# Graph layer: term rows in two float32r parts, a fourth selected column in every fourth pair, two one-hot buffers

**Profiler page.** The page is one execution under the profiler, slowest core; times in us unless marked ns, Lnnn a source line. Parts: engine busy times, 40 slices in busy tenths (PEclk is TensorE's granted clock), DMA queues, the critical chain, the costliest instruction groups (busy, mean ns, idle before and its releaser), DMA issues.

```text
span 3394.0 us, 50502 instructions
## 1 busy us (share of the span) xinstructions
PE 3143.3 (93%) x14306; PEld 2377.7 (70%) x14306; DVE 2536.5 (75%) x4366; ACT 748.6 (22%) x1058; POOL 2533.3 (75%) x2651
## 2 busy tenths in 40 slices
PE   2699999999999999999999999999999999999996
PEld 1477777777777777676777777777776777777774
DVE  8387887887887777777777777776777777777776
ACT  5022222222222222222222222222222222222221
POOL 6777777777777777777777777777777777777774
PEclk9799999999999999999999999999999999999998
DMA  5623333333333333333333333333333333333331
GB/s 129 158 70 81 81 80 77 79 79 81 80 77 81 75 78 70 76 73 74 72 74 77 71 76 71 76 76 70 76 73 74 74 74 75 69 78 72 75 70 33
DMA packets 239673, 263.56 MB, mean 78 GB/s; under 512 B 80044, under 2 KB 193310, under 8 KB 233072
## 3 DMA queue, kind: packets, MB, share of 16 engines
q10 hardware_dynamic: 20790, 103.55, 12.3%
q1 hardware_dynamic: 134330, 115.08, 11.2%
q0 software_dynamic: 84352, 43.18, 10.5%
HBM read 250.01 MB, written 11.62 MB: 77 GB/s over the span
## 4 chain that ended last, share of the span: by engine, by line
POOL 46%; PE 29%; issue 15%; DVE 4%; DMA 3%; SPq 2%; POOLq 1%; DVEq 0%; ACT 0%
POOL feat L517 46%; PE ps_spare L608 16%; PE ps_hid L617 3%; PE ps_hid L619 3%; DMA feat<-h_rows,idx 2%; PE ps_picked L649 2%; PE ps_val L628 2%; PE ps_feat L575 1%; SPq L336 1%; PE ps_val L638 1%; DVE feat_t L919 1%; DVE sel_tmp L994 0%; POOLq L505 0%; SPq L303 0%; DVE best L1033 0%
## 5 line engine op out<-in xcount | busy, mean ns | idle before, releaser
L517 POOL DMA_INDIRECT feat<-h_rows,idx x2620 | 2516.5, 960 | 817.4 <-issue 790.2
L608 PE MATMUL ps_spare<-table,key_hot 128*128 128x448 f32 x8456 | 1942.7, 385 | 31.0 <-DVE key_hot L983 25.0
L608 PEld LDWEIGHTS ps_spare<-table,key_hot 128*128 128x128 f32 x8456 | 1616.0, 193 | 266.1 <-issue 127.6
L1033 DVE TENSOR_TENSOR best<-ps_picked,best 32x64 f32 x1612 | 356.1, 221 | 565.9 <-PE ps_picked L649 376.9
L983 DVE TENSOR_TENSOR key_hot<-key_ring,ps_iota 128x896 fp32r<-128x896 f32 x604 | 650.7, 1078 | 30.4 <-DMA key_ring<-key_rows 30.4
L617 PE MATMUL ps_hid<-feat_t,w_blk 128*128 128x512 f32 x806 | 432.7, 618 | 0.0
L994 DVE SCALAR_TENSOR_TENSOR sel_tmp<-off_place,offset,ps_spare 128x448 f32<-128x448 f32 x604 | 407.4, 675 | 12.3 <-PE ps_spare L608 9.3
L619 PE MATMUL ps_hid<-edge_hot,dst_rows 128*128 128x512 f32 x806 | 411.6, 592 | 0.0
L1001 DVE TENSOR_REDUCE feat<-sel_tmp 128x32 f32<-128x448 f32 x604 | 374.5, 620 | 20.8
L758 ACT ACTIVATE hidden<-ps_hid,b_col 128x1024 f32<-128x1024 f32 x202 | 225.4, 1116 | 606.3 <-PE ps_hid L619 606.3
L770 ACT CAST ends<-ps_val 128x512 fp32r<-128x512 f32 x202 | 118.2, 585 | 1020.7 <-PE ps_val L638 1015.7
(11 more groups left out here) (122 smaller groups left out, 770.8 us busy)
## 6 DMA issues: line engine op xcount, KB each, us to landing
dst_rows<-loc_rows ACTq DMA_DIRECT2D x98, 512.0 KB
feat_t<-attr_rows_in ACTq DMA_DIRECT2D x98, 512.0 KB
feat<-h_rows,idx POOLq DMA_INDIRECT x2620
key_ring<-key_rows SPq DMA_DIRECT2D x101, 384.0 KB, 3.4
dst_rows<-term_rows SPq DMA_DIRECT2D x404, 64.0 KB
dst_rows<-keep_rows SPq DMA_DIRECT2D x100, 256.0 KB
term_rows<-best SPq DMA_DIRECT2D x3, 1792.0 KB
idx<-src_cols_in SPq DMA_DIRECT2D x51, 32.0 KB
```

What stands on the lines that cost most here:

```text
L517: nc.gpsimd.indirect_dma_start(feat[:, slot, k, :], None, h_dram, bass.IndirectOffsetOnAxis(ap=idx[:, c % IDX, k:k + 1].bitcast(U32), axis=0),
L608: mm = pe.matmul(ps_sel[j % 2], key_hot[:, j % HOTS, g, :], table[half][:, g, :], start=(g == 0 and half == 0), stop=(g == SG - 1 and half ...
L1033: mm = nc.vector.tensor_tensor(col, ps_picked[D * q:D * q + D, to:to + WIN], col, ALU.max)
```

**Old kernel.**

| what | value |
|---|---|
| median of 3 runs | 3399.03 us (3394.15 to 3399.92) |
| the profiled execution | 3395.84 us, span 3394.0 us |
| mean granted TensorE clock | 0.976 |
| PE busy | 3143.3 us (93%) |
| PEld busy | 2377.7 us (70%) |
| DVE busy | 2536.5 us (75%) |
| ACT busy | 748.6 us (22%) |
| POOL busy | 2533.3 us (75%) |
| gathers (L517) | 2620, 960 ns each, 817.4 us idle before them |
| selection products (L608) | 8456, 604 selected columns |

**Computes.**

```python
def _L0_gnn_ref(x, edge_index, edge_attr, W1, b1, W2, b2):
    rol, col = (edge_index[0], edge_index[1])
    e_feat = jnp.concatenate([x[rol], x[col], edge_attr], axis=-1)
    h = jax.nn.relu(e_feat @ W1 + b1)
    v = h @ W2 + b2
    x_cand = jax.ops.segment_max(v, col, num_segments=num_nodes)
    return jnp.maximum(x_cand, x[:, -v.shape[-1]:])

h = jnp.maximum(_layernorm(x, axis=-1), 0.0)
x = x + _L0_gnn_ref(h, edge_index, edge_attr_32, L0_gnn_W1, L0_gnn_b1, L0_gnn_W2, L0_gnn_b2)
```

**Change tried.**

- In every fourth pair four columns are selected and 12 of its 16 columns are gathered instead of 13; the other three pairs of four keep three selected columns and 13 gathers. `columns(v)` counts the columns selected before pair v.
- `edge_hot` is float32r. The term rows are split: ScalarE copies them into a float32r tile, VectorE subtracts that from the rows into a second one, and the term product becomes two float32r products.
- The one-hots of keys have two buffers instead of four.
- TensorE selects the columns in another order: two before the step's end as before, and one or two in its middle, on either side of the second layer's products.
- `falls`, a tile of the prologue, gets room of its own, in bfloat16, and the load of x for the residual sum moves from the prologue to behind the last selection.

```diff
-SEL = 3
-HOTS = 4
+SEL = (3, 3, 3, 4)
+SPAN = len(SEL)
+HOTS = 2
+def columns(v):
+    return sum(SEL) * (v // SPAN) + sum(SEL[:v % SPAN])
...
-        edge_hot = sb("edge_hot", [P, 2, 4 * P])
+        edge_hot = sb("edge_hot", [P, 2, 4 * P], F32R)
+        term_half = [sb(f"term_half{n}", [P, 2, P], F32R) for n in range(2)]
...
         def gathered(c):
-            return COLS - 1 - c % TWO
+            return COLS - (SEL[c // TWO % SPAN] + c % TWO) // TWO
...
             def first_layer(i, v):
                 pe.wait_ge(S["edge_hot_ready"], i * UP + v + 1)
+                pe.wait_ge(S["term_split"], i * UP + v + 1)
                 pe.wait_ge(S["feat_t_ready"], i * UP + v + 1)
                 for c in range(wide(i, v)):
...
-                    mm = pe.matmul(ps_hid[:, c, :], term_ring[:, slot, :], edge_hot[:, c, :],
-                                   start=False, stop=True, skip_group_check=True)
+                    for half in range(2):
+                        mm = pe.matmul(ps_hid[:, c, :], term_half[half][:, c, :], edge_hot[:, c, :],
+                                       start=False, stop=half == 1, skip_group_check=True)
...
             def step(i, v):
-                ahead = [j for j in range(SEL * v + 2 * SEL - 1, SEL * v + 3 * SEL - 1) if is_column(i, j)]
+                mid = [j for j in range(columns(v + 1) + 2, columns(v + 2)) if is_column(i, j)]
+                ahead = [j for j in range(columns(v + 2), columns(v + 2) + 2) if is_column(i, j)]
                 if later(i, v - 1):
                     turn_ends(i, v - 2)
                 turn_features(i, v)
-                for j in ahead[0:1]:
+                for j in mid[0:1]:
                     select(i, j)
                 if later(i, v - 1):
                     pick_ends(i, v - 2)
                 if later(i, v):
                     second_layer(i, v - 1)
+                for j in mid[1:2]:
+                    select(i, j)
                 first_layer(i, v)
-                for j in ahead[1:3]:
+                for j in ahead:
                     select(i, j)
...
+            def round_terms(i, v):
+                n, slot = wide(i, v), TWO * v % RING
+                if v % 2 == 0:
+                    act.wait_ge(s_aux[v // 2 % 2], i * (2 * AUX) + (v // 4 * AUX + AUX))
+                nc.scalar.copy(term_half[0][:, 0:n, :], term_ring[:, slot:slot + n, :]).then_inc(S["term_hi_ready"], 1)
...
             def step(i, v):
                 if later(i, v):
                     rectify(i, v - 1)
+                round_terms(i, v)
                 if later(i, v - 1):
                     take_ends(i, v - 2)
...
+            def split_terms(i, v):
+                n, slot = wide(i, v), TWO * v % RING
+                dve.wait_ge(S["term_hi_ready"], i * UP + v + 1)
+                nc.vector.tensor_tensor(term_half[1][:, 0:n, :], term_ring[:, slot:slot + n, :],
+                                        term_half[0][:, 0:n, :].bitcast(F32), ALU.subtract
+                                        ).then_inc(S["term_split"], 1)
...
             def step(i, v):
-                ahead = [j for j in range(SEL * v + SEL, SEL * v + 2 * SEL) if is_column(i, j)]
+                ahead = [j for j in range(columns(v + 1), columns(v + 2)) if is_column(i, j)]
                 if later(i, v - 1):
                     scan(i, v - 2)
                     place_ends(i, v - 2)
                 place_edges(i, v)
+                split_terms(i, v)
                 for j in ahead[0:1]:
                     take_selected(i, j)
...
-                for j in ahead[2:3]:
+                for j in ahead[2:]:
                     take_selected(i, j)
```

More of the change, by code:

```diff
@@ L103, in gnn_layer @@
         key_hot = sb("key_hot", [P, HOTS, SG, P], F32R)
-        key_ring = sb("key_ring", [P, 4 * SEL, P])
+        key_ring = sb("key_ring", [P, columns(4), P])
+        falls = sb("falls", [P, CE], BF16)
+        sel_tmp = sb("sel_tmp", [P, SN])
         offset = sb("offset", [P, NSEL])
-        sel_tmp = sb("sel_tmp", [P, SN])
         key_i = sb("key_i", [P, SG], I32)
@@ L149, in gnn_layer @@
         turned_h = [running[:, par, :, :] for par in range(2)]
-        falls = edge_hot[:].rearrange("p c e -> p (c e)")
         staged = [feat_t[:, 2 * n:2 * n + 2, :].rearrange("p a c -> p (a c)") for n in range(4)]
@@ L190, in gnn_layer @@
             base_step fall_done keep_staged end_staged half_ready end_turned end_kept loc_staged stage_pad zeros_ready term_stored
-            chunk_begun followed feat_turned feat_t_ready edge_hot_ready hid_sum hid_ready val_sum val_ready
+            chunk_begun followed term_hi_ready term_split feat_turned feat_t_ready edge_hot_ready hid_sum hid_ready val_sum val_ready
             best_half run_ready ends_turned ends_ready ends_split pick_ready best_done best_zero
@@ L254, in gathered @@
         def gathered(c):
-            return COLS - 1 - c % TWO
+            return COLS - (SEL[c // TWO % SPAN] + c % TWO) // TWO
         def is_column(i, j):
-            return not known(i) or j < SEL * (NP - 1) + 1
+            return not known(i) or j < columns(NP - 1) + 1
         def column(j):
-            n = j % SEL
-            return TWO * (j // SEL) + min(n, 1), COLS - 1 - n // 2
+            v = max(v for v in range(NP) if columns(v) <= j)
+            n = j - columns(v)
+            return TWO * v + (0, 1, 1, 0)[n], COLS - 1 - n // 2
         def load_rows(eng, s, half, count):
@@ L351, in load_key @@
             def load_key(s, half):
-                lo, n = half * 2 * SEL, 2 * SEL
+                lo, n = columns(2 * half), columns(2 * half + 2) - columns(2 * half)
                 sp.dma_start(key_ring[:, lo:lo + n, :].rearrange("p c e -> p (c e)"),
@@ L408, in _ @@
             sp.wait_ge(S["h_stored"], EVEN)
-            sp.wait_ge(S["key_out"], 16 * NSB)
-            sp.wait_ge(S["off_step"], 5)
-            win_dmas(sp.dma_start, x, x_even, False, 0, T, S["x_win_in"])
             sp.wait_ge(S["firsts_in"], 16)
@@ L418, in _ @@
             sp.wait_ge(S["end_turned"], NB)
+            sp.wait_ge(S["key_out"], 16 * NSB)
             for n in range(2):
-                load_key(2 * SEL * n, n)
+                load_key(columns(2 * n), n)
             for n in range(2):
@@ L424, in _ @@
                 load_keep(FOUR * n, n, FOUR)
-            sp.wait_ge(S["hots_made"], 2 * SEL)
-            load_key(4 * SEL, 0)
+            sp.wait_ge(S["hots_made"], columns(2))
+            load_key(columns(4), 0)
             def group(i, g):
                 if is_chunk(i, FOUR * g + 3 * FOUR):
-                    sp.wait_ge(S["hots_made"], i * (UNROLL * SEL) + 2 * SEL * (g + 2))
-                    load_key(i * (UNROLL * SEL) + 2 * SEL * (g + 3), (g + 1) % 2)
+                    sp.wait_ge(S["hots_made"], i * columns(UNROLL) + columns(2 * g + 4))
+                    load_key(i * columns(UNROLL) + columns(2 * g + 6), (g + 1) % 2)
                 sp.wait_ge(S["hid_sum"], i * UNROLL + 2 * g + 2)
@@ L444, in _ @@
                 group(0, g)
+            sp.wait_ge(S["sel_ready"], columns(NP - 1) + 1)
+            win_dmas(sp.dma_start, x, x_even, False, 0, T, S["x_win_in"])
             sp.wait_ge(S["best_done"], 1)
@@ L497, in follow @@
                 elif n == 6:
-                    pool.wait_ge(S["sel_ready"], i * (SEL * UNROLL) + SEL * v + 4)
+                    pool.wait_ge(S["sel_ready"], i * columns(UNROLL) + columns(v + 1) + 1)
                 elif n == 9:
-                    pool.wait_ge(S["sel_ready"], i * (SEL * UNROLL) + SEL * v + 5)
+                    pool.wait_ge(S["sel_ready"], i * columns(UNROLL) + columns(v + 1) + 2)
                 elif n == 11 and (not known(i) or v >= 2):
@@ L515, in step @@
                     if c >= TWO * LEAD or not known(i):
-                        follow(i, c // TWO - LEAD, c % TWO * gathered(0) + k)
+                        follow(i, c // TWO - LEAD, c % TWO * gathered(c - 1) + k)
                     nc.gpsimd.indirect_dma_start(
@@ L567, in turn_features @@
                 n = wide(i, v)
-                pe.wait_ge(S["sel_ready"], i * (SEL * UP) + (SEL * v + (SEL if n > 1 else 1)))
+                pe.wait_ge(S["sel_ready"], i * columns(UP) + (columns(v + 1) if n > 1 else columns(v) + 1))
                 for c in range(TWO * v, TWO * v + n):
@@ L602, in select @@
             def select(i, j):
-                pe.wait_ge(S["hots_made"], i * (SEL * UP) + j + 1)
+                pe.wait_ge(S["hots_made"], i * columns(UP) + j + 1)
                 if not known(i) or j > 1:
-                    pe.wait_ge(S["sel_step"], i * (SEL * UP) + j - 1)
+                    pe.wait_ge(S["sel_step"], i * columns(UP) + j - 1)
                 for g in range(SG):
@@ L675, in _ @@
             pe.wait_ge(S["table_ready"], 2)
-            for j in range(2 * SEL - 1):
+            for j in range(columns(1) + 2):
                 select(0, j)
@@ L977, in place_edges @@
```

(23 more changed lines are left out.)

**After the run.** Faster: a run takes 0.79% less time than it did.

The kernel after takes 3370.67 us (median of 4 runs, 3366.39 to 3373.28), against 3398.41 us for the kernel before in 4 runs. The ratio is 0.9921, with a 95% interval of 0.9908 to 0.9934: 27.7 us, or 0.8%, faster. The forecast was 3344 us: the time lies inside the range given, but the kernel gained only half of what was expected.

A forecast was written before the change was run, and what follows sets the result against it. The prediction took GpSimd's gathers to bound the kernel in mid-run, with TensorE close behind. Its sum was 3399 - 63 (gathers removed) + 8 = 3344 us, with a range of 3322 to 3395 us.

The forecast's parts named there:

- the gathers left out: On GpSimd, one gather fewer in every fourth pair: 0.315 us a pair, about 63 us over 202 pairs.
- the work of TensorE: Per pair on TensorE: 0.68 us more for selection, 0.84 us less for term products, net 0.16 us less.
- about 0.5 us of this exposed on TensorE in some steps, inside its slack of one microsecond: With two one-hot buffers a selection waits 1.7 us longer; about 0.5 us of it shows on TensorE in some steps.
- the slack: One microsecond on TensorE, inside which the exposed wait for one-hots was expected to stay.
- the term split pays: Two float32r term products at about 0.44 us replace float32 ones at 0.86 us, taking 0.84 us a pair off TensorE.
- The strongest way to slower: Halved buffers and longer VectorE steps tie TensorE and VectorE at 16.7 us a pair: about 3455 us; slower 0.11.
- Small terms: Prologue gives back a little; VectorE 0.95 us a pair more; later load of x a few microseconds at the end.

**Why the prediction was wrong.**

The forecast was 3344 us; the change gave 3370.67 us, against 3398.41 us before. Its direction and its source were right, its size was twice what came. The main cause is that, with two buffers for the one-hots and the new order, VectorE and TensorE wait for each other once in every pair (a step of two chunks): with two more buffers and each one-hot made three columns ahead, and nothing else changed, the kernel takes 3342.7 us, 28.0 us less.

**Right: the gathers left out.** The forecast took 0.315 us a pair, 63 us in all, from the gathers. The last gather starts 68.2 us earlier. With three columns selected in every pair and the rest of the change kept, the kernel takes 3391.8 us, so that the fourth column is worth 21 us of the 28 as the change stands. That the four-buffer kernel, at 3342.7 us, comes so near to the forecast is in part luck: its last gather starts only 59.2 us earlier than before, and its end is 5.7 us further behind it, where the forecast had 63 and 8 us.

**Right: the work of TensorE.** The forecast had two float32r products of 512 columns at 0.44 us in place of one float32 product at 0.86 us, and 0.68 us for a quarter of a selection. In the kernel after, the weight loads around the term products start 0.23 us apart where a float32r product runs and 0.43 us where one of the two instructions of a float32 product runs. With four one-hot buffers a three-column pair takes 14.29 us, against 15.06 us before: 0.77 us less, where 0.84 was forecast. The Trainium skill ("FP8 and Floating Point Precision", section TensorE Precision Notes) says that true float32 takes four passes through the array. The 0.86 us are 3.7 times the 0.23 us of the float32r product, which agrees if the latter is one pass; no run here shows the passes themselves.

**Wrong: "about 0.5 us of this exposed on TensorE in some steps, inside its slack of one microsecond".** This is the step that failed, in two ways.

First, the size. The forecast saw that a selection would wait 1.7 us longer for its one-hot, but took that for a delay that shows in some steps. It is a link of a closed ring: one-hot, middle selection, picked ends, `best`, the rest of VectorE's step, the next one-hot. In the ring neither engine can run ahead of the other. The relu, once a pair, counts the pairs: from 200 to 1000 us they are 15.87 us apart in the kernel after and 15.07 us with the four buffers. TensorE's waits for one-hots, from 160 to 1000 us, fall from 33.6 us on the products and 29.9 us on the weight loads to 0.8 us. So about 0.8 us was exposed in every pair in the mean, not 0.5 in some. It has two parts. Four pairs, three with three columns and one with four, take 62.1 to 62.5 us in the kernel after and 60.0 us with the four buffers, which is 0.55 us a pair. And once in eight pairs the engines' loops jump back (a loop turn): four pairs with a turn among them take 64.3 to 66.4 us, against 60.5 to 60.8 with the four buffers, which makes the other 0.25 us a pair in the mean. In the kernel before a turn costs nothing: four pairs take 60.24 us with and without one.

That it is the ring is also shown with two buffers kept and the one-hot made ahead of the sum of the masked column. This shortens the ring by 0.62 us and leaves no instruction out; the kernel takes 3347.5 us (15.24 us a pair). Four pairs without a loop turn are then at 60.0 to 60.1 us, as with four buffers, and only those with one are longer, 61.8 to 62.3 us.

Second, the slack. The forecast set TensorE's pair against that of the gathers, 16.1 us after the change, and took it that what is below is free. But GpSimd starts gathering at 29 us, and TensorE finishes its first pair at about 141 us, so TensorE has to make up that lead. It stays close behind the gathers only if the 201 intervals between the first relu and the last fit between 141 us and about 7 us behind the last gather (which is where the last relu stood before, at 3350.0 us with the last gather at 3343.0). In the kernel after that is (3281.8 - 140.9) / 201 = 15.63 us. Its mean over the whole run is (3327.2 - 140.9) / 201 = 15.85 us. It is 0.22 us too long, times 201 about 45 us, and these are the 45.6 us by which the end fell back behind the last gather. This is a sum over one execution of either kernel, and the two figures of 45 us are the same distance taken twice; no run changed the lead alone.

**Wrong as well: that the term split pays.** The forecast needed its 0.84 us of TensorE time. Left out of the kernel after, the time goes from 3370.7 to 3362.9 us, not up; left out of the kernel with four buffers, from 3342.7 to 3338.4 us, the same within the intervals. TensorE is then busy without a gap from 1000 to 2000 us, at 15.7 us a pair, about what it needs to end with the gathers. In the ring the freed time is only waited away, and the subtraction (0.41 us a pair on VectorE) lies in the ring.

**The strongest way to slower**, that the halved buffers and VectorE's longer steps form one ring, named the true mechanism, but with 16.7 us a pair, a figure that was worked out from no row. It turned out at 15.87 us, which only takes gain away and does not make the kernel slower. The two buffers alone, put into the kernel before, left it at 3398.5 us.

**Small terms.** The kernel after starts its first selection 8 us earlier (109.9 us instead of 118.0), behind a prologue without the load of x. That the load now comes at the end costs nothing: from the last `best` to the end of the span there are 32 us in both. That the 8 us come from the moved load was not tried by itself. VectorE's work grew by 0.83 us a pair (2536.5 to 2704.7 us in 202 pairs), where 0.95 was forecast.

**What to carry to other kernels.**

Before halving a set of buffers, follow the ring that they close: add up the instructions of every engine from the moment when a buffer is filled to the moment when it can be filled again, and compare that with the pair of the engine that should set the pace; an engine's busy share (VectorE had 20% idle here) did not show it. When a producer starts a hundred microseconds ahead of its consumer, the consumer's slack is not the difference of their paces, but what is left after it has made up the lead. And where a wait closes a ring, try another order of the same instructions first: one swap brought 23 of the 28 us that two more buffers brought. A cost that fell into slack before, here the loop turn, has to be counted again once its engine is part of a ring.

**What the runs showed of the hardware.**

- A loop turn keeps VectorE idle for 1.6 us in the mean and 1.9 us at most (36.0 us in 23 waits ahead of the scan in the kernel after); in the ring a turn made eight pairs about 2.8 us longer, and in the kernel before, nothing. The Trainium skill ("Runtime: NRT & Kernel Launch", section Instruction fetch mechanics) says that a taken branch to a target outside the window of instructions held costs a fetch; this would fit, but no run here tells it from other costs of the turn.
- GpSimd's rate hardly depends on all this: 792 to 796 gathers from 1000 to 2000 us in every kernel run here, 1.26 us each, with VectorE between 747 and 814 us busy. Small differences add up, though: the last of 2570 gathers starts between 3274.8 and 3287.2 us in the five kernels that have so many, and the last of 2620 between 3335.1 and 3345.2 us in the three others. What moves it is open.
- The granted clock was 0.976 before and 0.989 after. From 200 to 1000 us it is 1.00 in both, and over that stretch the pair grew from 15.06 to 15.87 us, so the clock has no part in the longer pair.
